# Attention without a mask: one head to an exponential, three PSUM banks for each kind of scores

**Profiler page.** How to read it: one execution, slowest core, us unless ns; L and a number is a source line. 1 busy time by engine, 2 the same in 40 slices (tenths; PEclk the granted TensorE clock), 3 DMA queues, 4 the chain that set the end, 5 groups by cost and what they waited for, 6 DMA issues and landing times. The chain is left out here.

```text
span 2497.6 us, 32140 instructions
## 1 busy us (share of the span) xinstructions
PE 1969.7 (79%) x11881; PEld 866.5 (35%) x11881; DVE 1315.3 (53%) x2906; ACT 1009.0 (40%) x1490; POOL 775.0 (31%) x836
## 2 busy tenths in 40 slices
PE   1788888455559989979999967999998457769998
PEld 0233333233325545544444431222222233333343
DVE  0666666277636666731010106888885348934444
ACT  0365665311115555552232212777777222223332
POOL 2376575454431231201010011222220435621110
PEclk9798998677859999989999986999999766779999
DMA  7234222000034234200000013223320100000000
GB/s 180 51 65 84 57 54 50 1 1 0 1 83 81 53 78 77 53 1 0 1 0 0 1 36 68 52 52 81 72 52 1 42 1 0 1 0 9 8 6 13
DMA packets 70371, 91.43 MB, mean 37 GB/s; under 512 B 13356, under 2 KB 63884, under 8 KB 65340
## 3 DMA queue, kind: packets, MB, share of 16 engines
q1 hardware_dynamic: 64648, 84.42, 16.4%
q10 hardware_dynamic: 5568, 4.96, 0.6%
HBM read 49.10 MB, written 39.85 MB: 36 GB/s over the span
## 5 line engine op out<-in xcount | busy, mean ns | idle before, releaser
L508 DVE TENSOR_REDUCE mx<-ps 128x1 f32<-128x512 f32 (+3 forms) x1536 | 765.9, 550 | 369.7 <-PE ps L272 218.6
L418 ACT ACTIVATE Pr<-ps 128x1024 f32<-128x1024 f32 (+3 forms) x768 | 616.2, 811 | 375.2 <-PE ps L249 228.8
L272 PE MATMUL ps<-Kst,Qst 63*128 63x512 bf16 (+3 forms) x1536 | 451.4, 353 | 105.5 <-DMA Kst<-parts_scratch 60.8
L249 PE MATMUL ps<-Qst,Kst 64*128 64x512 bf16 (+3 forms) x1536 | 412.0, 343 | 62.3 <-issue 39.1
L292 PE MATMUL ps<-Pr,V 128*32 128x512 f32 (+3 forms) x3072 | 344.2, 521 | 39.5 <-ACT ctxU L424 28.6
L249 PEld LDWEIGHTS ps<-Qst,Kst 64*128 64x128 bf16 x1536 | 110.5, 95 | 405.8 <-ACT Pr L418 222.7
L2324 POOL TENSOR_TENSOR ve<-mv,eps 128x4 f32<-128x4 f32 x64 | 14.1, 220 | 678.0 <-DVE mv L2313 677.9
L272 PEld LDWEIGHTS ps<-Kst,Qst 63*128 63x128 bf16 x1536 | 123.5, 95 | 247.5 <-DVE mx L508 169.4
L1163 DVE SCALAR_TENSOR_TENSOR f_shared<-ps,w_L_s_w,f_own 128x512 f32<-128x512 f32 x32 | 23.4, 749 | 262.5 <-ACT f_own L1125 227.2
L2296 PE MATMUL ps<-ident,xn 128*128 128x128 f32 x224 | 46.1, 341 | 99.2 <-POOL xn L2336 89.8
L1075 PE MATMUL ps<-f_shared,w_L_h2T 128*128 128x512 f32 x256 | 112.0, 596 | 6.2 <-ACT f_shared L1118 6.2
(11 more groups left out here) (258 smaller groups left out, 3172.4 us busy)
## 6 DMA issues: line engine op xcount, KB each, us to landing
Qst<-parts_scratch SPq DMA_DIRECT2D x48, 384.0 KB, 5.5
Kst<-parts_scratch SPq DMA_DIRECT2D x48, 384.0 KB, 8.5
parts_scratch<-qpart SPq DMA_DIRECT2D x48, 192.0 KB, 2.7
parts_scratch<-kpart SPq DMA_DIRECT2D x48, 192.0 KB, 2.7
parts_scratch<-qpart SPq DMA_DIRECT2D x48, 128.0 KB, 2.6
parts_scratch<-kpart SPq DMA_DIRECT2D x48, 128.0 KB, 2.6
parts_scratch<-qpart SPq DMA_DIRECT2D x48, 64.0 KB, 2.3
parts_scratch<-kpart SPq DMA_DIRECT2D x48, 64.0 KB, 2.3
```

The costliest lines, as they stand in the source:

```text
L249: mm = pe.matmul(out, k.Kst[rows, b.par, 2 * q + tile, P * jt:P * jt + P], k.Qst[rows, b.par, 2 * q + tile, T - W:T], start=True, stop=not ...
L272: mm = pe.matmul(ps[:, 4 + a, lo:lo + W], k.Qst[rows, n.par, pair, P * it:P * it + P], k.Kst[rows, n.par, pair, 0:W], start=True, stop=not ...
L418: act.activation(k.Pr[:, g % 2, 2 * tile:2 * tile + 2, 0:W], ps[:, 2 * tile:2 * tile + 2, 0:W], ACT.Exp).then_inc(self.s_exp.sem, 1)
L508: dve.tensor_reduce(k.mx[:, half, at:at + 1], ps[:, 4 + a, lo:lo + W], AX_X, ALU.max, negate=True).then_inc(self.s_max.sem, 1)
```

**Old kernel.**

| | before |
|---|---|
| time, median of 3 runs | 2500.97 us (2496.4 to 2503.28) |
| the profiled execution's own time | 2499.38 us |
| its span in the trace | 2497.6 us |
| first table load for exponentials of the attention without a mask | 1537.6 us |
| its last exponential | 1939.5 us |
| stretch 1710 to 1760 us: TensorE, VectorE, ScalarE, GpSimd busy | 47.37, 42.36, 35.92, 13.27 us |
| granted TensorE clock in that stretch, share of full speed | 1.00 |

**Task.**

```python
x = x + _L2_attn_ref(_layernorm(x, axis=-1), L2_attn_W_qkv)

def _L2_attn_ref(z, W_qkv):
    b, n, D = z.shape
    k = K_HEADS
    Dh = D // k
    qkv = jnp.einsum('bnd,ed->bne', z, W_qkv)
    qkv = qkv.reshape(b, n, k, 3, Dh).transpose(3, 0, 2, 1, 4)
    q, kk, v = (qkv[0], qkv[1], qkv[2])
    scale = 1.0 / jnp.sqrt(jnp.asarray(Dh, dtype=z.dtype))
    scores = jnp.einsum('bhnd,bhmd->bhnm', q, kk) * scale
    A = jax.nn.softmax(scores, axis=-1)
    out = jnp.einsum('bhnm,bhmd->bhnd', A, v)
    return out.transpose(0, 2, 1, 3).reshape(b, n, D)
```

**Patch.** With the kind "full", the transposed scores of one head go to one of banks 0 to 2 in turn, the scores for maxima to one of banks 3 to 5 in turn, each exponential covers one head (128x512), and the context product of a group is issued in two halves of 256 columns, after the second and after the fourth head of the next group. The signals that count transposed scores and exponentials count 64 instead of 32 to a batch. The computation is the same.

```diff
@@ -153,6 +153,9 @@
         self.s_mrow = s("mrow", 64, 65)
         self.s_exp = s("exp", 32)
         self.s_scores_t = s("scores_t", 32)
+        if self.kind == "full":
+            self.s_exp = Signal(self.s_exp.sem, 64, before // 2, self.s_exp.start)
+            self.s_scores_t = Signal(self.s_scores_t.sem, 64, before // 2, self.s_scores_t.start)
         self.s_max = s("max", 64)
         self.s_scores = s("scores", 64)
         self.s_pv = s("pv", GROUPS)
@@ -223,6 +226,12 @@
     def span(self, it):
         return P * (it + 1) if self.causal else T
 
+    def bank_t(self, b, g, j):
+        return (64 * b.c + 4 * g + j) % 3
+
+    def bank_m(self, n, u):
+        return 3 + (64 * n.c + u) % 3
+
     def tensor(self, pe):
         k = self.k
         k.stage_starts(pe, self)
@@ -293,6 +302,48 @@
                                k.V[:, b.par, jt, 4 * q + a, :], k.Pr[:, g % 2, a, 0:W],
                                start=jt == 0, stop=jt == NT - 1, skip_group_check=True)
             mm.then_inc(self.s_pv.sem, 1)
+
+        def head_t(b, g, j):
+
+            q, jt = divmod(g, NT)
+            tile, a = j // 2, 1 - j % 2
+            rows = slice(64 * a, 64 * a + 64)
+            if g == 0 and j == 0:
+                pe.wait_ge(self.s_stacked.sem, self.s_stacked.at(b))
+            if j == 0 and g in (0, 8):
+                pe.wait_ge(self.s_mrow.sem, self.s_mrow.at(b, 32 * (1 + g // 8)))
+            pe.wait_ge(self.s_exp.sem, self.s_exp.at(b, 4 * g + j - 2))
+            pe.matmul(ps[:, self.bank_t(b, g, j), :], k.Kst[rows, b.par, 2 * q + tile, P * jt:P * jt + P],
+                      k.Qst[rows, b.par, 2 * q + tile, :], start=True, stop=True)\
+              .then_inc(self.s_scores_t.sem, 1)
+
+        def head_m(n, c, i):
+
+            pair, fills = self.fills(c)
+            a, u, (it,) = fills[i]
+            rows = slice(64 * a, 64 * a + MROW)
+            if u == 0:
+                pe.wait_ge(self.s_stacked.sem, self.s_stacked.at(n))
+            pe.wait_ge(self.s_max.sem, self.s_max.at(n, u - 2))
+            pe.matmul(ps[:, self.bank_m(n, u), :], k.Qst[rows, n.par, pair, P * it:P * it + P],
+                      k.Kst[rows, n.par, pair, :], start=True, stop=True).then_inc(self.s_scores.sem, 1)
+
+        def half_pv(b, g, half):
+
+            q, jt = divmod(g, NT)
+            lo, hi = half * T // 2, (half + 1) * T // 2
+            if half == 0:
+                if g == 0:
+                    pe.wait_ge(self.s_v.sem, self.s_v.at(b))
+                if jt == 0:
+                    pe.wait_ge(self.s_pv_sb.sem, self.s_pv_sb.at(b, q))
+                pe.wait_ge(self.s_exp.sem, self.s_exp.at(b, 4 * g + 4))
+            for a in range(4):
+                mm = pe.matmul(ps[32 * a:32 * a + 32, 6, lo:hi], k.V[:, b.par, jt, 4 * q + a, :],
+                               k.Pr[:, g % 2, a, lo:hi], start=jt == 0 and half == 0,
+                               stop=jt == NT - 1 and half == 1, skip_group_check=True)
+            if half == 1:
+                mm.then_inc(self.s_pv.sem, 1)
 
         misc = ps[:, 7, :]
         def transpose4(src, sig):
@@ -388,6 +439,16 @@
 
         def frame(f):
             for s, (b, g), (pb, pg), (mb, c) in slots(f):
+                if self.kind == "full":
+                    for j in range(4):
+                        if b.valid():
+                            head_t(b, g, j)
+                        if mb.valid():
+                            head_m(mb, c, j)
+                        if j in (1, 3) and pb.valid():
+                            half_pv(pb, pg, j // 2)
+                    misc_step(f, s)
+                    continue
                 for tile in range(2):
                     if b.valid():
                         ready_t(b, g, tile)
@@ -411,6 +472,14 @@
 
         def exps(b, g):
             W = self.width(g % NT)
+            if self.kind == "full":
+                for j in range(4):
+                    act.wait_ge(self.s_scores_t.sem, self.s_scores_t.at(b, 4 * g + j + 1))
+                    if j == 0:
+                        act.wait_ge(self.s_pv.sem, self.s_pv.at(b, g - 1))
+                    act.activation(k.Pr[:, g % 2, 2 * (j // 2) + 1 - j % 2, :], ps[:, self.bank_t(b, g, j), :],
+                                   ACT.Exp).then_inc(self.s_exp.sem, 1)
+                return
             for tile in range(2):
                 act.wait_ge(self.s_scores_t.sem, self.s_scores_t.at(b, 2 * g + tile + 1))
                 if tile == 0:
@@ -505,7 +574,8 @@
                 for it in its:
                     W, lo = self.span(it), self.place(its, it)
                     at = 16 * a + 4 * i + it
-                    dve.tensor_reduce(k.mx[:, half, at:at + 1], ps[:, 4 + a, lo:lo + W], AX_X,
+                    bank = self.bank_m(n, u) if self.kind == "full" else 4 + a
+                    dve.tensor_reduce(k.mx[:, half, at:at + 1], ps[:, bank, lo:lo + W], AX_X,
                                       ALU.max, negate=True).then_inc(self.s_max.sem, 1)
 
         def negm(n, half):
```

**After the run.** Run time went down by 1.6%.

| | before | after |
|---|---|---|
| time, median | 2502.12 us (2496.4 to 2503.4, 4 runs) | 2460.89 us (2458.4 to 2462.47, 4 runs) |
| after / before | | 0.9842, 95% interval 0.9823 to 0.986 |
| span in the trace | 2497.6 us | 2457.7 us |
| from the table load for the exponentials to the last exponential | 1537.6 to 1939.5: 401.9 us | 1537.7 to 1900.5: 362.8 us |
| from the first product of scores for maxima to the last exponential | 1506.6 to 1939.5: 432.9 us | 1510.9 to 1900.5: 389.6 us |

The kernel is 1.6% faster. The two medians alone give 0.9835, 41.2 us, and the ratio in the table 39.5 us; the interval covers both.

The account below looks back on a forecast made before the run. The prediction took no engine as full, with TensorE's ordered queue and its waits as the bound in attention without a mask; 8 batches x 3.8 us = 30 us off 2501 gave 2471 us, range 2450 to 2498.

Parts of the forecast that it names:

- VectorE lacked scores 7.0 us a batch: Attention without a mask, before the change: VectorE waits for scores from TensorE 41.7 us of 300, 7.0 us a batch.
- 3 to 4 of them would remain: Attention without a mask: of VectorE's 7.0 us wait a batch, 3 to 4 us stay, giving about 46.7 us a batch.
- one ordered queue of TensorE: Attention without a mask: TensorE takes instructions in order, so each wait for VectorE or ScalarE to free banks starves the other.
- 40 to 43 us of work on each of three engines: Attention without a mask, after the change: TensorE, VectorE and ScalarE each have 40 to 43 us of work a batch.
- The gain of a batch: Attention without a mask: a batch goes from 50.5 to about 46.7 us, 3.8 us less.
- the sum: Whole kernel: 8 batches of the attention without a mask x 3.8 us = 30 us off 2501.
- The price of the smaller exponentials: ScalarE, attention without a mask: 64 exponentials take 38.4 us where 32 take 32.8; its total rises from 36.4 to 42 a batch.
- The strongest case for the other side: Added exponential and TensorE work meets the same waits, a batch takes 51.5 us: 2509 us; chance of slower 0.09.
- The price of the split context: TensorE, attention without a mask: two context halves cost 1.28 instead of 1.07 us, 3.4 us a batch.
- three banks on either side would help: Attention without a mask: three banks each let TensorE run two heads ahead; with the split, most of VectorE's 7.0 us goes.
- The wait for the row of maxima: Attention without a mask: the wait for this row by DMA, 6.0 us in six, grows as the groups get shorter.

**Why the prediction was right, and where a step was off.**

In the attention without a mask TensorE makes two kinds of scores in PSUM: one of which VectorE takes the maxima, and transposed ones of which ScalarE takes the exponentials. The change gave each kind three banks (before: two for the maxima, two pairs for the transposed scores), made each exponential cover one head instead of two, and cut the product with V (the context) in halves.

**The main cause of the measured outcome is the third PSUM bank for the scores of the maxima.** With the whole change but two banks for the maxima the kernel took 2501.2 us, against 2500.3 us before and 2460.9 us with the change. The stage, from its first scores for maxima to its last exponential, took 432.9 us before, 432.5 with everything but that bank, and 389.6 with the change. With the third bank for the maxima, but two for the transposed scores and the context whole, the kernel took 2478.6 us against 2504.4 us for the kernel before, measured beside it, and the stage 412.0 us. So this bank, with the exponentials of one head that free the space for it, brings 20.9 of the 43.3 us. With it in place the third bank for the transposed scores brings 13.0 more (412.0 to 399.0) and the halves of the context 9.4 (399.0 to 389.6); without it the two together bring 0.4.

**The forecast itself held.** 2471 us was forecast with a range of 2450 to 2498; 2460.9 us was measured, a gain of 39.5 us (1.58% of 2502) where 30 was forecast.

**That VectorE lacked scores 7.0 us a batch, and that 3 to 4 of them would remain, was right.** It waited 18.3 us in 250 us, 3.4 us a batch. The mechanism, one ordered queue of TensorE in which a wait for one engine starves the other, was seen: with two banks TensorE waited 0.47 us for a free bank ahead of a context half and a projection of 1.12 us, and the distance from one group of maxima to the next grew from 3.28 to 3.74 us. The size is in part luck: the 3 to 4 us were a judgement from 40 to 43 us of work on each of three engines, of which ScalarE's 42 came out at 38.1, and no row gave TensorE's.

**The gain of a batch was mis-sized: 3.8 us forecast, 4.6 measured** (50.5 to 45.8, unrounded 50.47 to 45.85). VectorE's idle time in a batch fell by 4.0 us (7.8 to 3.7; 38.4 and 20.3 us in 250), nearly all of it the wait for scores. Its busy time, left as it was in the sum, fell by 0.6: a maximum went from 631 to 613 ns (214.1 us / 349), 1.2 us over 64, because longer runs let more of them overlap, and its other work in the stretch was 0.6 us a batch more. The sum also counted nothing ahead of the first exponential, where TensorE and VectorE work on the first maxima at a granted clock of 0.50, the level of 1.2 GHz: that took 34.5 us before (1506.6 to 1541.1) and 30.2 after (1510.9 to 1541.1), 4.3 us of the gain.

**The price of the smaller exponentials was the term furthest off.** 64 times 0.60 us, 38.4 us, was taken from a single one that stood alone; ScalarE's total was put at 42 us a batch. In a row they overlap: 188.0 us for 350 is 537 ns each, 34.4 us a batch, and ScalarE's total is 38.1 us, 1.7 more than before instead of 5.6. The strongest case for the other side, 2509 us, rested on that price. A row of the kernel after:

```profile
1896.86 4.20 ACT L480 ACTIVATE Pr<-ps 128x512 f32<-128x512 f32 x8 [0.39 <-PE ps L316]
```

The Trainium skill, ScalarE: Activation LUTs, section What ACT_TABLE_LOAD costs, says that instructions of ScalarE back to back overlap by about 93 ns; with 0.60 us for one alone, eight exponentials in 4.20 us overlap by 86 ns each ((8 x 0.60 - 4.20) / 7), and the trace agrees.

**The price of the split context was too high.** 3.4 us a batch were forecast as cost, from durations of 0.64 and 1.07 us. From the start of a half to the start of the next score product it was 0.57 us (1645.83 to 1646.40), from the start of a whole piece 1.00 us (1703.12 to 1704.12), so two halves cost 0.14 us more, by this estimate 2.2 us over 16 groups. That cost is more than earned: with the piece whole again the stage took 9.4 us longer, 1.2 us a batch. The forecast had the split shorten VectorE's wait, but that was 3.6 us a batch with the piece whole and 3.4 with the halves. The larger part is VectorE's busy time for a maximum, 627 ns with the piece whole (214.6 us / 342) and 613 with the halves, 0.9 us over 64.

**That three banks on either side would help was too even.** The argument didn't say which side mattered. With two banks for the maxima, three or four for the transposed scores made no difference (1.0001 and 1.0003 of the time before), although ScalarE's wait for scores fell from 68.5 to under 29 us in 250 us in both. The longer of the two waits before, ScalarE's 14 us a batch, could fall to 6 without any gain; some 27 us of it in 250 only moved to ScalarE's copies, and all its idle time fell from 69.6 to 60 us. VectorE's wait, half as long, was the one that counted.

**The wait for the row of maxima didn't grow.** It was forecast to rise as the groups got shorter. Six waits of TensorE's weight load for that DMA took 6.0 us in the traced 300 us before and six took 5.8 us in 250 us after: about 1 us each time in both. Why a shorter slot didn't lengthen it wasn't tried.

**What to carry to other kernels.**

When one engine feeds two others through an ordered queue, the length of a wait doesn't say which consumer needs the next bank. Here it was the busier one, VectorE (85% busy before, ScalarE 72%), although ScalarE waited twice as long; and TensorE's own waits don't settle it either, since a kernel in which it stood 124.8 us in 250 for ScalarE was still 1.0% faster than before. Give the next bank to the busier consumer first and try it against the other way; that this choice holds elsewhere isn't shown by one kernel. A finer instruction on the less busy consumer can pay beside the banks that it frees, even where it brings nothing by itself. Price the pieces of an instruction that is cut up by their distance in a row, not by the duration of one that stands alone. And where only one stage changes, compare the time of that stage: the three kernels without a gain agreed there within 0.4 us, while the median times of the unchanged kernel in the three comparisons differed by 4.

**What the runs showed of the hardware.**

- An exponential of 128x512 from PSUM takes 0.60 us alone and 0.54 us of busy time each over the stage; eight in a row took 4.20 us. The pair of 128x1024 took 1.02 us, so cutting it in two cost 0.05 us a pair and not 0.18.
- A maximum over 128x512 takes 645 ns of a pair (two in 1.29 us) and 605 ns in a run of twelve (7.26 us).
- A fourth bank for one consumer changed nothing beyond the intervals: for the transposed scores, beside two for the maxima, 1.0001 of the time before with three and 1.0003 with four; for the maxima, beside two for the transposed scores, 0.9896 with three and 0.9864 with four.
